# One block of engine programs for the rotary projection and the causal attention

**Trace summary.** The page is one execution under the profiler, slowest core; times in us unless marked ns, Lnnn a source line. Parts: engine busy times, 40 slices in busy tenths (PEclk is TensorE's granted clock), DMA queues, the critical chain, the costliest instruction groups (busy, mean ns, idle before and its releaser), DMA issues. The chain is left out here.

```text
span 1759.6 us, 25337 instructions
## 1 busy us (share of the span) xinstructions
PE 1255.4 (71%) x8946; PEld 721.3 (41%) x8946; DVE 1094.5 (62%) x2570; ACT 615.9 (35%) x1423; POOL 324.9 (18%) x390
## 2 busy tenths in 40 slices
PE   1323141789999999599979975378744788888766
PEld 0111121333333333366653334144522577787625
DVE  6888472789999990145452348587756455555444
ACT  1111131468788889122213212111111333332222
POOL 4445320000000000000001111133311123233211
PEclk7555575799999999699999988688876999989879
DMA  3000355200000000100000000000000000000000
GB/s 132 0 0 0 70 66 70 35 2 2 2 2 1 2 2 2 72 1 1 0 1 1 0 1 1 0 1 1 0 0 1 1 1 1 1 1 1 2 0 24
DMA packets 12735, 22.09 MB, mean 13 GB/s; under 512 B 1105, under 2 KB 11666, under 8 KB 12050
## 3 DMA queue, kind: packets, MB, share of 16 engines
q1 hardware_dynamic: 9170, 17.52, 4.2%
q10 hardware_dynamic: 3456, 3.15, 1.5%
HBM read 13.12 MB, written 1.05 MB: 8 GB/s over the span
## 5 line engine op out<-in xcount | busy, mean ns | idle before, releaser
L1231 DVE TENSOR_REDUCE l1b_max_parts<-l1b_ringA 128x2 f32<-128x1024 f32 (+4 forms) x288 | 318.3, 1161 | 25.3 <-PE l1b_ringA L1056 10.1
L1181 ACT ACTIVATE l1b_probs<-l1b_ringB 128x512 f32<-128x512 f32 x351 | 192.8, 618 | 39.0 <-PE l1b_ringB L1096 25.1
L1160 PE MATMUL front_bank<-l1b_probs,l_v_ones 128*32 128x256 f32 (+2 forms) x2176 | 168.8, 393 | 1.8 <-ACT l1b_probs L1191 0.8
L486 POOL TENSOR_TENSOR l_prod<-l_pr,l_qkv 128x2048 f32<-128x2048 f32 x16 | 86.3, 5391 | 71.2 <-ACT l_pr L441 71.2
L1506 DVE TENSOR_TENSOR l1d_act<-l1d_silu,l1d_vP 128x512 f32<-128x512 f32 x64 | 43.7, 688 | 73.7 <-ACT l1d_silu L1431 72.1
L161 PE MATMUL front_bank<-weights,l_front_out 128*128 128x128 f32 x92 | 18.8, 340 | 84.6 <-ACT l_front_out L354 57.4
L1069 PE MATMUL l1b_ringA<-l_kT,l_qT 64*128 64x512 bf16 x384 | 74.6, 387 | 5.0 <-DVE l1b_max_parts L1231 3.8
L1431 ACT ACTIVATE l1d_silu<-l1d_gP 128x512 f32<-128x512 f32 x64 | 38.2, 597 | 114.1 <-PE l1d_vP L1400 114.1
L1096 PE MATMUL l1b_ringB<-l_qT,l_kT 64*128 64x512 bf16 x351 | 70.6, 385 | 10.0 <-ACT l1b_probs L1181 7.8
L1160 PEld LDWEIGHTS front_bank<-l1b_probs,l_v_ones 128*32 128x32 f32 x2176 | 46.2, 108 | 66.2 <-issue 29.6
L1258 POOL CAST l1b_neg_max_parts<-l1b_neg_max 128x16 bf16<-128x16 f32 x16 | 3.2, 198 | 377.1 <-DVE l1b_neg_max L1236 377.1
(11 more groups left out here) (441 smaller groups left out, 2899.5 us busy)
## 6 DMA issues: line engine op xcount, KB each, us to landing
l_qT<-l_parts ACTq DMA_DIRECT2D x48, 64.0 KB
l_kT<-l_parts SPq DMA_DIRECT2D x48, 64.0 KB
weights<-in_w_dram SPq DMA_DIRECT2D x1, 2759.0 KB, 11.9
l1a_rope<-in_rope_dram SPq DMA_DIRECT2D x1, 2048.0 KB, 11.3
l_expert_weights<-in_experts_w_dram SPq DMA_DIRECT2D x1, 2048.0 KB, 7.5
l_kT<-in_pads_dram SPq DMA_DIRECT2D x2, 512.0 KB, 17.1
l_qT<-in_pads_dram SPq DMA_DIRECT2D x2, 512.0 KB, 23.7
l_expert_weights<-in_experts_w_dram SPq DMA_DIRECT2D x1, 1024.0 KB, 9.6
```

What stands on the lines that cost most here:

```text
L486: pool.tensor_tensor(prod2[j % 2][:, :].rearrange("p (h d g) -> p h d g", h=H, d=D), pr[:, j % 2, :].rearrange("p (h a g) -> p h a g", h=H ...
L1160: last = pe.matmul(oP[32 * j:32 * j + 32, a:b], M.Vg[:, kt, g * GH + j, :], PT[:, kt % TB, j, a:b], start=kt == 0, stop=kt == TB * qc + TB ...
L1181: last = act.activation(PT[:, k % TB, 2 * p + e, :], src[:, :], ACT.Exp, scale=scale)
L1231: dve.tensor_reduce(dst, src, AX.X, ALU.max).then_inc(s_max, 1)
```

**Old kernel.**

| | before |
|---|---|
| three runs | 1754.35, 1760.89, 1767.84 us (median 1760.89) |
| profiled execution | 1761.38 us, span 1759.6 us |
| busy share of the span: PE, DVE, ACT, POOL | 71%, 62%, 35%, 18% |
| rotary part | about 206.6 us to 307 us of the span |
| attention | from 307 us on |
| loads of parts | 48 by SP, 48 by ACT, 64 KB each |
| DMA queue q10 (those by ACT) | 3,456 packets for its 48 loads, 72 each |
| DMA queue q1 (those by SP, and all others) | 9,170 packets |
| row transfers | 32 by SP, 6 KB each |

**Reference program.**

```python
h = _layernorm(x, ln_w, ln_b)                      # x is itself layer-normed before
hc = causal depthwise convolution of h, 3 taps
q, k, v = jnp.split(hc @ attn_w, 3, axis=-1)       # 16 heads of 8 channels
q = q * cos + _rotate_half(q) * sin
k = k * cos + _rotate_half(k) * sin
scores = jnp.einsum('bqhd,bkhd->bhqk', q, k) / jnp.sqrt(jnp.float32(D))
scores = jnp.where(causal, scores, jnp.float32(-1e+30))
y = jnp.einsum('bhqk,bkhd->bqhd', jax.nn.softmax(scores, axis=-1), v)
```

**Patch.** The rotary part and attention are now one block of engine programs: each engine runs its rotary program and then its attention program, with no barrier and no clearing of semaphores between. The rotary part uses attention's PSUM banks and the memory of its probabilities as scratch. TensorE starts attention once the last block's rotations, values and turned h have been read out of PSUM. ScalarE issues only block 0's loads of q; SP issues all others. SP issues the last block's 24 loads in four lots of six, one after the rows of each of units 0 to 3. The rows of the negative maxima now lie in the memory of the q parts of even blocks, so the first copy of rows waits for block 2's loads.

```diff
-                rotary_qkv(nc, M)
-                attention(nc, M)
+                rotary_and_attention(nc, M)
...
-                for i in range(NB):
-                    sp.wait_ge(s_mid, 2 * i + 2)
-                    sp.wait_ge(s_lo, 2 * i + 2)
-                    for j, n in enumerate(KTERMS):
-                        for e in range(2):
-                            sp.dma_start(M.KT[SLOT * e + D * j:SLOT * e + D * j + D, :, cols(i)],
-                                         part[SLOT * e:SLOT * e + SLOT, i % 2, 1, n, :]).then_inc(M.s_ld[i], 16)
...
-                    act.wait_ge(s_mid, 2 * i + 1)
-                    act.wait_ge(s_lo, 2 * i + 1)
-                    for j, n in enumerate(QTERMS):
-                        for e in range(2):
-                            act.dma_start(M.QT[SLOT * e + D * j:SLOT * e + D * j + D, :, cols(i)],
-                                          part[SLOT * e:SLOT * e + SLOT, i % 2, 0, n, :]).then_inc(M.s_ld[i], 16)
...
+def rotary_qkv(S, M, ringA, ringB, probs):
+
+    outer, inner = NormOnAct(S, "outer"), NormOnAct(S, "inner")
+    hn = M.W[:, AT["l0_qkv"][0]:AT["l0_qkv"][0] + BL].rearrange("p (t f) -> p t f", t=TB)
+    turnP = M.front_bank
+    xP = [[ringA[x][:, e, :] for e in range(2)] for x in range(2)]
+    vP = ringB[0][:, :].rearrange("p (t f) -> p t f", t=TB)
+    piece = lambda a, n: probs[:, a * BL:(a + n) * BL].rearrange("p (n q) -> p n q", n=n)
+    rope = probs[:, 0:2 * T].rearrange("p (n q) -> p n q", n=2)
+    c, rot, rest = piece(8, 3), piece(11, 2), piece(13, 2)
+    hT = probs[:, 15 * BL:16 * BL + 2]
+    part = M.part
...
+    def q_loads(eng, i, terms=range(len(QTERMS))):
+        eng.wait_ge(s_mid, 2 * i + 1)
+        eng.wait_ge(s_lo, 2 * i + 1)
+        for j in terms:
+            for e in range(2):
+                eng.dma_start(M.QT[SLOT * e + D * j:SLOT * e + D * j + D, :, cols(i)],
+                              part[SLOT * e:SLOT * e + SLOT, i % 2, 0, QTERMS[j], :]).then_inc(M.s_ld[i], 16)
+
+    def k_loads(eng, i, terms=range(len(KTERMS))):
+        eng.wait_ge(s_mid, 2 * i + 2)
+        eng.wait_ge(s_lo, 2 * i + 2)
+        for j in terms:
+            for e in range(2):
+                eng.dma_start(M.KT[SLOT * e + D * j:SLOT * e + D * j + D, :, cols(i)],
+                              part[SLOT * e:SLOT * e + SLOT, i % 2, 1, KTERMS[j], :]).then_inc(M.s_ld[i], 16)
+
+    def last_loads(eng, n):
+
+        k_loads(eng, NB - 1, range(3 * n, 3 * n + 3)) if n < 2 else q_loads(eng, NB - 1, range(3 * n - 6, 3 * n - 3))
+
+    def sync(sp):
+        sp.dma_start(rope[:, :, :], M.rope_in).then_inc(s_rope, 16)
+        for x, (dst, row) in enumerate(((M.KT, 1), (M.QT, 0))):
+            for e in range(2):
+                sp.dma_start(dst[SLOT * e + NTERM:SLOT * e + SLOT, :, :],
+                             M.pads[row:row + 1, :, :].broadcast_to([SLOT - NTERM, HP, T])).then_inc(M.s_pad, 16)
+        for i in range(NB - 1):
+            k_loads(sp, i)
+            if i > 0:
+                q_loads(sp, i)
...
+            if i == 0:
+                q_loads(act, 0)
...
+    def psum_read(pe):
+
+        pe.wait_ge(s_rot, 2 * NB)
+        pe.wait_ge(s_v, NB)
+        pe.wait_ge(s_hT, NB)
+
+    return sync, tensor, scalar, gpsimd, vector, psum_read, last_loads
...
+    nmT = M.part[0:4 * PARTS, 0, 0, 0:2, :]
...
+        pe.wait_ge(M.s_pad, N_PAD)
+        psum_free(pe)
...
+                act.wait_ge(s_mP, u + 1)
+                if u == 0:
+                    act.wait_ge(M.s_ld[2], N_LD)
+                if u >= 2:
+                    rows_loaded(act, u - 2)
+                act.copy(nmT[:, u % 2, :], ringA[bank_of[it][0] // 2][0:4 * PARTS, 0, :]).then_inc(s_mT, 1)
...
+    def sync(sp):
+        for u, (g, qc) in enumerate(units):
+            sp.wait_ge(s_mT, u + 1)
+            for e in range(2):
+                sp.dma_start(M.QT[SLOT * e + NTERM:SLOT * e + NTERM + PARTS, 2 * g:2 * g + 2, qc * BL:(qc + 1) * BL],
+                             nmT[2 * PARTS * e:2 * PARTS * (e + 1), u % 2, :]).then_inc(s_row[u % 2], 16)
+            if u < 4:
+                last_loads(sp, u)
+        rows_loaded(sp, len(units) - 2)
+        rows_loaded(sp, len(units) - 1)
...
+def rotary_and_attention(nc, M):
+
     with ExitStack() as ctx:
-        S = Scratch(nc, ctx, "l1b")
+        R, S = Scratch(nc, ctx, "l1a"), Scratch(nc, ctx, "l1b")
         ringA = [S.ps(f"ringA{k}", [P, 2, BL]) for k in range(2)]
         ringB = [S.ps(f"ringB{k}", [P, BL]) for k in range(3)]
...
+        probs = S.sb("probs", [P, TB * (GH * BL + P)])
+        *rotary, psum_read, last_loads = rotary_qkv(R, M, ringA, ringB, probs)
+        attend = attention(S, M, ringA, ringB, probs, psum_read, last_loads)
 
         with nc.Block() as block:
+            @block.sync
+            def _(sp):
+                rotary[0](sp)
+                attend[0](sp)
```

More of the change, by code:

```diff
@@ new lines, in rotary_qkv, with tensor, begin, scalar @@
+def rotary_qkv(S, M, ringA, ringB, probs):
[9 more added lines that the diff above has]
+    part = M.part
+    s_rope = S.sem("rope_loaded")
+    s_turned = S.sem("h_turned")
+    s_hT = S.sem("hT_ready")
+    s_hist = S.sem("history_kept")
+    s_c = S.sem("conv_ready")
+    s_qP = S.sem("q_in_psum")
+    s_kP = S.sem("k_in_psum")
+    s_vP = S.sem("v_in_psum")
+    s_v = S.sem("v_ready")
+    s_rot = S.sem("turned_ready")
+    s_hi = S.sem("high_part")
+    s_rest = S.sem("remainder_ready")
+    s_mid = S.sem("middle_part")
+    s_lo = S.sem("low_part")
+    s_zero = S.sem("v_cleared")
+    own_dve = S.sem("own_dve")
+    own_pool = S.sem("own_pool")
+    x_tile = lambda i: lambda j: M.X[:, i * TB + j, :]
+    u_tile = lambda i: lambda j: M.U[:, i * TB + j, :]
+    cols = lambda i: slice(i * BL, (i + 1) * BL)
+    def q_loads(eng, i, terms=range(len(QTERMS))):
[24 more added lines that the diff above has]
+                q_loads(sp, i)
+    def tensor(pe):
+        def begin(i):
+            pe.wait_ge(inner.done, i + 1)
+            turn(pe, M, turnP, hn).then_inc(s_turned, 1)
+        begin(0)
+        for i in range(NB):
+            pe.wait_ge(s_c, i + 1)
+            if i > 0:
+                pe.wait_ge(s_rot, 2 * i)
+            for n, w in enumerate(("m_q", "m_qr")):
+                last = pe.matmul(xP[0][n][:, :], M.w(w), c[:, 2, :], start=True, stop=True)
+            last.then_inc(s_qP, 1)
+            for n, w in enumerate(("m_k", "m_kr")):
+                last = pe.matmul(xP[1][n][:, :], M.w(w), c[:, 2, :], start=True, stop=True)
+            last.then_inc(s_kP, 1)
+            if i > 0:
+                pe.wait_ge(s_v, i)
+            for j in range(TB):
+                last = pe.matmul(vP[:, j, :], c[:, 2, j * P:(j + 1) * P], M.w("m_v"), start=True, stop=True)
+            last.then_inc(s_vP, 1)
+            if i + 1 < NB:
+                begin(i + 1)
+    def scalar(act):
+        def begin(i):
+            act.wait_ge(s_hist, i + 1)
+            act.wait_ge(s_turned, i + 1)
+            act.activation(hT[:, 2:2 + BL], turnP[:, :], ACT.Identity, scale=M.w("m_ln1w"), bias=M.w("m_ln1b")).then_inc(s_hT, 1)
+        def outer_apply(i):
+            outer.act(act, x_tile(i), u_tile(i), i)
+        def inner_apply(i):
+            inner.act(act, u_tile(i), lambda j: hn[:, j, :], i)
+        def high(i, x):
+            act.wait_ge(s_rot, 2 * i + x + 1)
+            act.copy(part[:, i % 2, x, 0, :], rot[:, x, :]).then_inc(s_hi, 1)
+        def middle(i, x):
+            act.wait_ge(s_rest, 2 * i + x + 1)
+            act.copy(part[:, i % 2, x, 1, :], rest[:, x, :]).then_inc(s_mid, 1)
+        outer_apply(0)
+        inner_apply(0)
+        begin(0)
+        for i in range(NB):
+            more = i + 1 < NB
+            if more:
+                outer_apply(i + 1)
+            if i >= 2:
+                act.wait_ge(M.s_ld[i - 2], N_LD)
+            high(i, 0)
+            act.wait_ge(s_vP, i + 1)
+            act.wait_ge(s_zero, 1 if i < 2 else 2)
+            act.copy(M.Vg[:, i * TB:(i + 1) * TB, :, 0:D],
+                     vP[:, :, :].rearrange("p t (h d) -> p t h d", h=H)).then_inc(s_v, 1)
+            high(i, 1)
+            if more:
+                inner_apply(i + 1)
+            middle(i, 0)
+            middle(i, 1)
+            if more:
+                begin(i + 1)
+            if i == 0:
+                q_loads(act, 0)
+    def gpsimd(pool):
+        outer.pool(pool, M, 0)
+        inner.pool(pool, M, 0)
+        half = NT // 2
+        for k in range(2):
+            pool.memset(M.Vg[:, k * half:(k + 1) * half, :, :], 0.0).then_inc(own_pool, 1)
+            pool.wait_ge(own_pool, 2 * k + 1)
+            pool.memset(M.Vg[:, k * half:(k + 1) * half, :, D:D + 1], 1.0).then_inc(own_pool, 1)
+            pool.wait_ge(own_pool, 2 * k + 2)
+            pool.sem_inc(s_zero, 1)
+            outer.pool(pool, M, k + 1)
+            inner.pool(pool, M, k + 1)
+        outer.pool(pool, M, 3)
+        inner.pool(pool, M, 3)
+    def vector(dve):
```

(219 more changed lines are left out.)

529 lines of the change are left out of this document (122 added, 407 removed).

**Outcome.** The kernel now needs 0.95% less time.

Six runs of the changed kernel took 1741.54 to 1745.84 us, median 1743.88 us; six of the kernel before, beside them, 1752.54 to 1767.84 us, median 1762.19 us. The ratio is 0.9905, 95% interval 0.9877 to 0.9934. The profiled executions span 1741.3 and 1759.6 us.

A forecast was written before the change was run, and what follows sets the result against it. Where the change acts, the loads of parts were taken as the bound, not an arithmetic engine. Removing the gap and backlog (-17 us) plus 3 us given back made -14 us: 1747 us, range 1737 to 1772 us.

The forecast's parts named there:

- The gap: Between VectorE's last low parts (290.5 us) and 306.98 us: the change removes 16.5 us idle; attention starts near 290.5 us.
- The wait for block 2's loads: At attention's first row copy: ready near 301 us, it waits for block 2's loads, landed near 306 us.
- The landing: First unit's row transfers: no backlog ahead, landing about 2.5 us after issue; transposed scores at about 309 instead of 326 us.
- What comes back: In attention's first units: six loads ahead of each next row transfer, about 0.9 us each, cost 1 to 4 us back.
- the sum of the prediction: Whole kernel: -17 us gained plus 3 us given back makes -14 us, nearly all on the path; 1747 us.
- One queue as fast as two: Loads of parts: the forecast stands if one queue moves them as fast as two.
- The reason that the prediction gave: For one queue's pace: q10, nearly alone, kept the DMA engines 57% busy, as much as both queues together later.
- The rival with a queue paced by itself at 2 us a load: Blocks 1 and 2 land near 310 and 355 us; about 1795 us; no own chance, 0.24 for over 1% slower.
- SP's issuing: SP issuing the q loads of blocks 1 and 2: given no term of its own in the sum.

**Why the prediction held, and what it had wrong.**

**The cause of the gain.** The kernel became 17 to 18 us faster (ratio 0.9905) because the last token block's 24 loads left the place between the rotary part and attention's first rows. Attention's units 0 to 11 don't need them. In the old place they cost twice: an idle gap of 16.5 us, some 15.5 us of it the time in which SP and ScalarE issued them while all other engines waited at the barrier, and then a backlog that made the first row transfers take 7.95 us instead of 2.8 us from issue to the transposed scores. Two proofs: with only these loads moved, in two blocks of engine programs and with the q loads of blocks 0 to 2 still by ScalarE, the kernel took 1747.55 us (ratio 0.9926); with the two parts put together but the loads left in place and with their issuers, it took 1762.70 us (1.0015), no gain. Moving the loads gained in every one of the four settings of the other two parts, 13 to 19 us by the medians, and 5 us where the shared block and SP's issuing had already taken some of it. The rest, up to some 5 us, goes with SP issuing the other q loads: without the shared block 1741.89 us instead of 1747.55 us, with no run of one kernel reaching into those of the other; with it 1743.9 us instead of 1749.39 us, where the intervals of the ratios overlap.

**The gap.** The prediction took the 16.5 us between VectorE's last low part and its first work of attention as removed. The gap did go: the first maximum came 19.2 us earlier, 16.5 us by the gap, 1.2 us because VectorE no longer waits for the first scores (the changed kernel makes them before it is ready), and 1.6 us because its last low part was done earlier. But the prediction credited the change as a whole and never asked which part did it. The trace had the answer: the issuing, done at 305.5 us, filled the gap that ended at 306.98 us, and the barrier costs 1 us (0.93 us of idle time when the last loads alone were moved away).

**The wait for block 2's loads.** It said that the first copy of rows would not start when ready, near 301 us, but when block 2's loads have landed, near 306 us by a count of packets. The copy started at 303.09 us, ended by a DMA after 14.86 us idle. The mechanism was right and its size 3 us too large, because the loads went faster than the packets of the kernel before suggested.

**The landing.** 2.5 us were forecast for rows without a backlog ahead of them; 2.8 us were measured. The first transposed scores came at 306.47 us, against 309 us forecast and 326.13 us before.

**What comes back.** The prediction gave 1 to 4 us back for the six loads ahead of each next row transfer, 3 us in the sum. This term is the step that failed: nothing came back. The lots were issued between 305.37 and 329.8 us, and from the first attention output to the fourth, 320.85 to 346.72 us, the changed kernel took 25.87 us, as the kernel before did without any lots. A lot of six holds SP for 3.98 us, and the next copy of rows (308.92 us) began 5.8 us after the first, so SP was free in time:

```profile
305.37 3.98 SPq L646 DMA_DIRECT2D l_kT<-l_parts  x6
...
308.92 0.57 ACT L1209 CAST l_parts<-l1b_ringA 12x512 bf16<-12x512 f32 x1 [0.15 <-PE l1b_ringA L1144]
...
309.52 1.53 SPq L1276 DMA_DIRECT2D l_qT<-l_parts  x2
```

Without this term the sum of the prediction is -17 us, or 1744 us, and 1743.88 us was measured. That it fits to the tenth is luck in part: in the profiles the first transposed scores came 19.7 us earlier, not 17 us, and the sum holds nothing of what TensorE's clock did after them. From the first transposed scores to the end of attention the kernel before took 382.8 us and the changed one 380.6 us: from the scores to the first output it took 14.4 us instead of 15.7 us, at a mean granted clock of 0.92 instead of 0.77, and from the fourth output to the fifth 24.8 us instead of 26.1 us, at 0.94 instead of 0.87. Behind attention 3.6 us were lost again, where TensorE was busy 7.2 us longer with the same matmuls at 0.86 instead of 0.87.

**One queue as fast as two.** The conclusion held: one queue moved 1,364 packets in 16 us, two had moved 1,215. The rival with a queue paced by itself at 2 us a load, and 1795 us, did not come about. The Trainium skill says in "DMA: Bandwidth & Descriptors", section "Issuing engines are not separate DMA queues", that DMAs run on the same 16 DMA engines whichever engine starts them. This case's trace agrees in that packets took 58% of the engines' time in these 16 us, with one queue and with two. The reason that the prediction gave was no reason, though. It was that share, 57% with one queue and with both. It is 56 to 59% in almost every stretch full of loads, in every kernel profiled, while the packets moved in 8 us range from about 500 to over 900. So an equal share does not show an equal pace.

**SP's issuing.** The prediction held it neutral. By itself it was: 1761.19 us, since the barrier then stands behind 24 loads of one issuer. With the loads among the rows it took 5.7 us off (1747.55 to 1741.89 us; by the ratios 9 us), and in the shared block with the loads ahead 14 us (1762.70 to 1748.57 us; by the ratios 12 us). In each of the four pairs that differ in this part alone, the kernel with the loads by SP also spreads less over its runs. A steadier and on the mean faster pace of one queue would explain both, but one profile of each kernel doesn't show it: with two queues the traces have 576 to 807 packets in 8 us between 264 and 304 us, with one 584 to 910. Why one issuer is better stays open.

**The shared block.** It was the largest part of the diff, and with the loads out of the way no gain of it is shown: without it, and with both changes of the loads, the kernel took 1741.89 us (ratio 0.9873), with it 1743.88 us (0.9905). Only where the last loads stayed in place and SP issued them all did it gain, 1748.57 us (0.9945) instead of 1761.19 us (0.9987); with the loads issued by both engines it did not (1762.70 us). With the loads out of the way, its head start of 1.9 to 3.4 us on VectorE is lost again at the first copy of rows, which has to wait for block 2's loads because the block's memory was saved by putting the rows into the part buffer. From the first maximum to that copy the two profiles of the changed kernel took 14.05 and 13.40 us, and 9.33 us where nothing but TensorE was waited for, so the wait is 4.7 and 4.1 us. With a row buffer of its own the kernel took 1739.69 us in four runs. A small price is seen in all six profiles with the shared block: from attention's last output to the first copy of heads they need 2.27 us, the four without it 1.70 us.

**What to carry to other kernels.**

When engines idle at a barrier, look at what its last arrival was doing before asking how to remove the barrier: here it was issuing DMAs, at 0.7 to 1.3 us each, that no unit of work before the thirteenth needed. Small urgent transfers waited behind the large ones issued before them (two of 6 KB took 2.8 to 3.0 us to the matmul that waits for them with nothing queued, 5.9 to 17.1 us behind loads), so put bulk loads behind the first urgent ones, in lots that fit the time between two of them. And follow an early start to the wait that it runs into: work that began 21 us earlier was, by the median, worth nothing as long as it had to wait for the same backlog. Last, before a few microseconds between two executions are given to an edit, compare a long stretch that it does not touch: here one such stretch took 1045.8 to 1051.6 us, with TensorE's clock.

**What the runs showed of the hardware.**

The same loads of 64 KB (64 rows of 1 KB, memory to memory within SBUF) went at 0.63 to 1.16 us each, by execution and stretch: 497 packets in the 8 us from 240 us in the changed kernel, 910 in the 8 us from 288 us in the kernel with two blocks and both changes of the loads, at 72 packets a load. The share of the DMA engines' time in which packets were under way stayed at 50 to 59%, so the packets themselves got shorter, from about 0.15 us (58% of 16 x 8 us over 497) to 0.07 us (50% over 910). In all profiles the pace rose from about 500 packets in 8 us near 240 us to about 600 and more from 272 us on, as long as the queues were full; by how much differed between kernels with the same arrangement of queues. The kernel before, which waits for all 96 loads, took from 1752.5 to 1772.4 us in its runs, and two of the variants fell into two groups each, with medians 7 and 9 us apart. How much of this is the pace of the loads and how much the clock behind attention is open, as is what sets the pace.

The issue of one such load took 0.66 us with little queued (six in 3.98 us). With many queued it took 0.69 us (twelve in 8.28 us, all by SP, last loads ahead of the rows) to 0.88 us (twelve in 10.54 us, in the changed kernel) by SP, and with both engines issuing, in the kernel before, 1.24 us by SP (twelve in 14.90 us) and 1.27 us by ScalarE (twelve in 15.22 us).
